# Ten target tiles of layer 1 by indirect DMA and 32-column one-hot products, in a two-layer graph network

### What does this kernel compute?

```python
h = relu(layernorm(x))
agg = segment_sum(edge_attr, dst) / max(count, 1)          # layer 0
x = x + (relu(concat([agg, h]) @ W1 + b1) @ W2 + b2)
h = relu(layernorm(x))
summed = segment_sum(h[src], dst)                          # layer 1
deg = max(segment_sum(1, dst), 1)
out = x + h @ w_self.T + b_self + (summed / deg) @ w_neigh.T
```

### What does the change do?

Layer 1's target tiles are split: tiles 10 to 48 go through couples and dense products as before, tiles 0 to 9 ("near") do not. `htab` is also stored to `table` in memory. For a near tile, four windows of 32 nodes have ten chunks of 128 edge slots each; GpSimd fetches the 128 rows of a chunk (1 KB each) by one indirect DMA, 20 to a burst, two bursts to a tile, into one buffer `near`. A chunk's rows are multiplied with a one-hot of 32 columns into the window's strip of PSUM bank 7. One near tile is done with every four dense tiles. The bias is added in `result`, no longer on GpSimd, and both weight products go into one sum.

```diff
+    GB = 5
+    GT = 2 * GB
+    DB = CB - GB
+    DT = TN - GT
+    NK = DB // KB
+    GW = 32
+    GC = 10
+    GR = 2 * (P // GW) * GC
+    GHALF = GC * (P // GW) // 2
+    BURSTS = 2 * GT
...
# sync: the table's stores
+            def store_h1(i, q):
+                u = 2 * i + q
+                sp.wait_ge(s_tab[q], i + 1)
+                sp.dma_start(table[bass.ds(2 * u * P, 2 * P), :].rearrange("(t p) d -> p t d", p=P),
+                             htab[:, bass.ds(2 * u, 2), :]).then_inc(n_table, 16)
...
# gpsimd: edge slots, then the rows
-            for b in range(CB):
+            for b in range(DB):
...
+            for b in range(GB):
+                for k, v in enumerate((dst, src)):
+                    pool.indirect_dma_start(gidx[0:GR, k, b, :], None, v.rearrange("(e a) -> e a", a=1),
+                                            bass.IndirectOffsetOnAxis(ap=gstart[:, b:b + 1], axis=0)).then_inc(s_near, 16)
...
-                def add_bs(t):
-                    pool.wait_ge(s_h1, t + 1)
-                    v = tile_of(xr, t)
-                    pool.tensor_tensor(v, v, bsbc[:, :], ALU.add).then_inc(s_bs, 1)
-
-                loop(pool, add_bs, 0, TN)
+                pool.wait_ge(n_table, 16 * U)
+                pool.wait_ge(s_nearsrc, 1)
+                for n in range(BURSTS):
+                    if n > 0:
+                        pool.wait_ge(s_burst, n)
+                    for k in range(GHALF):
+                        pool.indirect_dma_start(near[:, k, :], None, table,
+                                                bass.IndirectOffsetOnAxis(ap=nearsrc[:, n * GHALF + k:n * GHALF + k + 1],
+                                                                          axis=0)).then_inc(s_rows, 16)
...
# tensor: products of both kinds, the sums of the near tiles, the order of a tile
+            def products(m, into):
+
+                pe.wait_ge(s_trs, m + 1)
                 for k, w in enumerate((wns, wss)):
                     for h in range(DH):
...
+                        ins = pe.matmul(into[:, 0:D], bothT[:, (2 * k + h) * P:(2 * k + h + 1) * P], w[:, h, :],
+                                        start=(k == 0 and h == 0), stop=(k == 1 and h == DH - 1))
...
+            def near_sums(n, half, before):
+
+                if before is not None:
+                    pe.wait_ge(s_res, before)
+                pe.wait_ge(s_rows, 16 * GHALF * (n + 1))
+                pe.wait_ge(s_onenear, n + 1)
+                for k in range(GHALF):
+                    w = k % (P // GW)
+                    ins = pe.matmul(bank[7][w * GW:(w + 1) * GW, :], onenear[:, k, :], near[:, k, :],
+                                    start=(half == 0 and k < P // GW), stop=(half == 1 and k >= GHALF - P // GW))
+                ins.then_inc(s_burst, 1)
...
+                    if isinstance(i, int) and i == 0 and c < 2:
+                        pe.wait_ge(s_nearsrc, 1)
+                    else:
+                        pe.wait_ge(s_res, m - (c < 2))
                     for s in range(ST):
                         if not last:
                             couples(t + 1, s)
                         ins = dense(t, par, cut[s], cut[s + 1])
...
+                        if not first:
+                            if s == 2:
+                                transposes(m - (c == 0))
+                            if s == 4:
+                                products(m - (c == 0), bank[5 - par])
+                            if c == 0 and s == 5:
+                                transposes(m)
+                            if c == 0 and s == 6:
+                                products(m, bank[7])
                     ins.then_inc(s_dense, 1)
+                    if c % 2 == 1:
+                        near_sums(2 * i + c // 2, c // 2, 5 * i if later(i) and c == 1 else None)
...
+                tile(DT // 4, 0)
+                tile(DT // 4, 1)
+                tile(DT // 4, 2, last=True)
+                m = 5 * (DT // 4) + 2
+                near_sums(BURSTS - 1, 1, None)
+                transposes(m)
+                products(m, bank[4])
+                transposes(m + 1)
+                products(m + 1, bank[7])
...
# vector: the one-hots of a burst
+                def one_near(n):
+                    if later(n):
+                        dve.wait_ge(s_burst, n)
+                    dve.tensor_tensor(onenear, iota16[:, 0:GW].unsqueeze(1).broadcast_to([P, GHALF, GW]),
+                                      nearkey[:, bass.ds(n * GHALF, GHALF)].unsqueeze(2).broadcast_to([P, GHALF, GW]),
+                                      ALU.is_equal).then_inc(s_onenear, 1)
```

More of the change, by code:

```diff
@@ L90, in gnn_kernel @@
     assert TF % XL == 0 and XPARTS < H0[0] and FE == 64 and NP >= N + WIN and 2 * P >= NEED * LAG
-    assert TN % 4 == 1 and T == TN + 1 and CB % KB == 0 and CB == U and BC * KEYS <= 512
-    assert KEY0 == BESIDE + 1 and CB // KB == 5 and E < 2 ** 24
+    assert DT % 4 == 3 and DT // 4 + 1 == GT and T == TN + 1 and DB % KB == 0 and CB == U and BC * KEYS <= 512
+    assert KEY0 == BESIDE + 1 and NK == 4 and E < 2 ** 24 and GR <= P and GB * GR <= 512
     ctx = ExitStack()
@@ L121, in gnn_kernel @@
         invT = sb("invT", [P, T], F32)
-        relT = sb("relT", [P, G, CH], F32)
+        wide = sb("wide", [P, 5 * HID + 2 * GB * SL + G * CH], F32)
+        relT = wide[:, 5 * HID + 2 * GB * SL:].rearrange("p (g c) -> p g c", c=CH)
         base = sb("base", [1, G], I32)
         flag = sb("flag", [1, 2], I32)
-        kreg = sb("kreg", [P, 2, CB, SL], I32)
+        kreg = sb("kreg", [P, 2, DB, SL], I32)
         pairs16 = kreg[:, :, :, :].rearrange("p k b s -> p (k b s)").bitcast(F16).rearrange(
             "p (k j d) -> p k j d", k=2, d=2)
-        w1a = sb("w1a", [P, HID], F32)
-        w1b = sb("w1b", [P, DH, HID], F32)
-        w2s = sb("w2s", [P, HB, D], F32)
+        w1a = wide[:, 0:HID]
+        w1b = wide[:, HID:3 * HID].rearrange("p (h n) -> p h n", h=DH)
+        w2s = wide[:, 3 * HID:5 * HID].rearrange("p (h n) -> p h n", h=HB)
+        gidx = wide[:, 5 * HID:5 * HID + 2 * GB * SL].bitcast(I32).rearrange("p (k b s) -> p k b s", k=2, b=GB)
+        gidxf = wide[:, 5 * HID:5 * HID + 2 * GB * SL].rearrange("p (k b s) -> p k b s", k=2, b=GB)
+        near = wide[:, 0:GHALF * D].bitcast(F16).rearrange("p (k d) -> p k d", d=2 * D)
         wns = sb("wns", [P, DH, D], F32)
@@ L146, in gnn_kernel @@
         tiles_before = sb("tiles_before", [T, CB], F32)
-        node0 = sb("node0", [P, CB], F32)
+        below_windows = sb("below_windows", [P, 2, GR], F32)
+        node0 = sb("node0", [P, DB], F32)
+        gchunk = sb("gchunk", [GR, 5], F32)
+        gchunki = sb("gchunki", [GR, 1], I32)
+        gnode0 = sb("gnode0", [GR, GB], F32)
+        gstart = sb("gstart", [GR, GB], U32)
+        gshift = sb("gshift", [GR, GB], F32)
         oreg = sb("oreg", [P, 2, KB * SL], F32)
@@ L185, in gnn_kernel @@
         bothT = hbuf[:, 1, :, :].rearrange("p k d -> p (k d)")
-        finished = [hbuf[:, 0, q, :] for q in range(2)]
+        finished = [hbuf[:, 0, q, :] for q in range(2)] + [h0buf[:, 0, :]]
+        neigh16 = more[:, :, :].rearrange("p a s -> p (a s)")
+        onenear = neigh16[:, 0:GHALF * GW].rearrange("p (k w) -> p k w", w=GW)
+        nearkey = neigh16[:, KB * SL:KB * SL + GB * GR]
+        nearsrc = aggn[:, :, :].rearrange("p q n -> p (q n)").bitcast(U32)[:, 0:GB * GR]
         space = kreg[:, :, :, :].rearrange("p k b s -> p (k b s)")
@@ L276, in gnn_kernel @@
         s_h1 = sem("s_h1")
-        s_bs = sem("s_bs")
+        s_near = sem("s_near")
+        s_nearin = sem("s_nearin")
+        s_neartr = sem("s_neartr")
+        s_nearsrc = sem("s_nearsrc")
+        s_rows = sem("s_rows")
+        s_onenear = sem("s_onenear")
+        s_burst = sem("s_burst")
         s_trp = sem("s_trp")
@@ L427, in _, with store_two, result, five @@
                 load_any(GF, last_edge_rows)
-            with sp.If(in_places(sp)):
[L431 to L442, removed]
+            def store_h1(i, q):
[3 more added lines that the diff above has]
+                             htab[:, bass.ds(2 * u, 2), :]).then_inc(n_table, 16)
+            def store_two(i):
+                store_h1(i, 0)
+                store_h1(i, 1)
+            loop(sp, store_two, 0, U // 2)
+            store_h1(U // 2, 0)
+            with sp.If(in_places(sp)):
+                def result(t, m, q, n=P):
+                    sp.wait_ge(s_res, m + 1)
+                    sp.dma_start(out[bass.ds(t * P, n), :], finished[q][0:n, :]).then_inc(s_out[q], 16)
+                def five(i):
+                    for c in range(4):
+                        result(GT + 4 * i + c, 5 * i + c, c % 2)
+                    result(i, 5 * i + 4, 2)
+                loop(sp, five, 0, DT // 4)
+                m = 5 * (DT // 4)
+                result(TN - 3, m, 0)
+                result(TN - 2, m + 1, 1)
+                result(TN - 1, m + 2, 0, REST)
```

(210 more changed lines are left out.)

52 lines of the change are left out of this document (18 added, 34 removed).

### What does the profiler show before the change?

The page is one execution under the profiler, slowest core; times in us unless marked ns, Lnnn a source line. Parts: engine busy times, 40 slices in busy tenths (PEclk is TensorE's granted clock), DMA queues, the critical chain, the costliest instruction groups (busy, mean ns, idle before and its releaser), DMA issues.

```text
span 1347.5 us, 33456 instructions
## 1 busy us (share of the span) xinstructions
PE 1265.7 (94%) x12199; PEld 992.7 (74%) x12199; DVE 867.4 (64%) x1828; ACT 567.0 (42%) x1042; POOL 127.4 (9%) x148
## 2 busy tenths in 40 slices
PE   2869999999998879599999999999999999999997
PEld 2868888888887658477777777777777777777775
DVE  3546666566665456877677777767777766676772
ACT  3662232333322224544444444544444444444452
POOL 2001110110101660000000000000000000000000
PEclk9879999999998979699999999999999999999999
DMA  3985444333441110000000000000000000000000
GB/s 110 302 253 170 126 125 130 119 118 121 125 122 44 46 46 1 1 5 9 9 12 8 8 8 8 8 8 8 12 8 8 8 8 8 8 12 8 8 8 12
DMA packets 46778, 72.58 MB, mean 54 GB/s; under 512 B 5764, under 2 KB 19544, under 8 KB 46722
## 3 DMA queue, kind: packets, MB, share of 16 engines
q1 hardware_dynamic: 45122, 68.57, 16.6%
q0 software_dynamic: 1600, 3.28, 0.9%
HBM read 65.43 MB, written 6.40 MB: 53 GB/s over the span
## 4 chain that ended last, share of the span: by engine, by line
PE 87%; DMA 3%; DVE 3%; ACT 2%; another core or an unknown queue 2%; issue 2%; DVEq 1%; SPq 0%; ACTq 0%
PE bank L998 39%; PE couples L816 13%; PE couples L991 10%; PE bank L1019 6%; PE bank L849 6%; PE bank L839 5%; PE bank L837 3%; PE bank L1009 2%; DMA hreg<-in_dst_dram 1%; DMA kreg<-in_edge_attr_dram 1%; PE couples L808 1%; DMA xr<-in_x_dram 1%; PE couples L839 1%; DVE hids L1377 1%
## 5 line engine op out<-in xcount | busy, mean ns | idle before, releaser
L998 PE MATMUL bank<-hreg,areg 128*128 128x512 f16 x2401 | 588.4, 382 | 0.0
L1377 DVE TENSOR_TENSOR hids<-iota,kreg 128x1024 bf16<-128x1024 f16 (+1 forms) x784 | 465.3, 640 | 111.9 <-PE couples L991 110.3
L712 ACT ACTIVATE areg<-couples 128x784 bf16<-128x784 f32 x392 | 323.1, 824 | 396.7 <-PE couples L991 396.7
L998 PEld LDWEIGHTS bank<-hreg,areg 128*128 128x128 bf16 x2401 | 309.5, 144 | 121.9 <-issue 1.1
L816 PEld LDWEIGHTS couples<-oreg,kreg 128*64 128x64 f32 x3232 | 207.6, 144 | 42.9 <-issue 31.6
L816 PE MATMUL couples<-oreg,kreg 128*64 128x48 f32 x3232 | 219.3, 229 | 18.4 <-DMA kreg<-in_edge_attr_dram 10.1
L991 PEld LDWEIGHTS couples<-hids 128*128 128x128 bf16 x3136 | 184.4, 99 | 69.1 <-DVE hids L1377 4.5
L991 PE MATMUL couples<-hids 128*128 128x98 bf16 x3136 | 208.1, 209 | 4.5 <-DVE hids L1377 3.3
L817 PE MATMUL couples<-oreg,ones 128*64 128x48 bf16 x1616 | 200.7, 213 | 0.0
L817 PEld LDWEIGHTS couples<-oreg,ones 128*64 128x64 bf16 x1616 | 167.9, 109 | 0.0
L1153 DVE TENSOR_TENSOR oreg<-iota,relT 128x384 f32<-128x384 f32 x202 | 114.8, 569 | 4.6 <-issue 4.4
(11 more groups left out here) (124 smaller groups left out, 919.3 us busy)
## 6 DMA issues: line engine op xcount, KB each, us to landing
kreg<-in_edge_attr_dram SPq DMA_DIRECT2D x202, 256.0 KB, 2.9
xr<-in_x_dram SPq DMA_DIRECT2D x6, 1024.0 KB, 7.3
out_dram<-hbuf SPq DMA_DIRECT2D x48, 128.0 KB, 1.7
hreg<-in_dst_dram SPq DMA_DIRECT2D x1, 512.0 KB
w1b<-in_L_gnn_W_dram SPq DMA_DIRECT2D x1, 512.0 KB, 7.3
w2s<-in_L_gnn_W_dram SPq DMA_DIRECT2D x1, 512.0 KB, 7.5
kreg<-in_dst_dram,startu POOLq DMA_INDIRECT x25
kreg<-in_src_dram,startu POOLq DMA_INDIRECT x25
```

Of the source, the lines that this page charges most:

```text
L712: act.activation(step.rearrange("p (a k) -> p a k", a=2), cpl[s % 2][:, :, 0:BC * KEYS], ACT.Copy).then_inc(s_adj, 1)
L998: ins = pe.matmul(bank[4 + par], adj[:, par, :, h], htab[:, h, :], start=(h == 0), stop=(h == TN - 1))
L1377: ins = dve.tensor_tensor(o[:, q, :, :].rearrange("p c (v d) -> p c v d", d=2), iota16[:, 0:size].rearrange("p (v d) -> p v d", d=2).unsqu ...
```

### How fast was the old version?

| | before |
|---|---|
| time, median of 3 runs | 1349.5 us (1348.33 to 1352.53) |
| profiled execution: its time, its span | 1349.28 us, 1347.5 us |
| PE busy | 1265.7 us (94%) |
| PE weight loads (PEld) busy | 992.7 us (74%) |
| DVE (VectorE) busy | 867.4 us (64%) |
| ACT (ScalarE) busy | 567.0 us (42%) |
| POOL (GpSimd) busy | 127.4 us (9%) |
| granted TensorE clock, mean | 0.969 |
| chain of waits: PE's share | 87% |
| DMA: moved | 72.58 MB |

### Faster or slower?

New time over old: 1.2015, so slower.

| | before | after |
|---|---|---|
| time, median | 1349.5 us (1344.15 to 1352.98, 10 runs) | 1629.0 us (1607.71 to 1636.63, 10 runs) |
| ratio, 95% interval | 1 | 1.2015 [1.1965, 1.2064] |
| profiled execution: its time, its span | 1349.28, 1347.5 us | 1637.96, 1636.2 us |
| PE busy | 1265.7 us (94%) | 1283.6 us (78%) |
| DVE busy | 867.4 us (64%) | 780.4 us (48%) |

What follows compares the result with a forecast made beforehand. TensorE was taken to set layer 1's pace. Dropped dense tiles −157.7, transposes and products +21.7, 400 matmuls +35, end stall +14, second chain behind it +4, key work −2: −85 us, about 1265 us, range 1235 to 1330.

Steps and rivals of the forecast that it cites:

- 27 us, which fits into the two dense tiles (31.5) between bursts: Layer 1, GpSimd: a burst of 20 gathers takes 27 us, hidden behind two dense tiles of TensorE lasting 31.5 us.
- The sum itself: Whole kernel: −157.7 + 21.7 + 35 + 14 + 4 − 2 = −85 us, giving about 1265 us.
- the 35 taken: Near tiles' 400 matmuls of 512 columns on TensorE: 35 us; 87 one after another, 22 if wholly overlapped.
- The stall at the end: End of layer 1: only one dense tile without couples (about 13 us) covers the last burst, a stall of 14 us.
- the forecast's pieces: TensorE in layer 1: a dense target tile lasts 15.77 us; a near tile's transposes and products take 2.17 us.
- The way to slower that was named: Gathers slow beside VectorE's one-hots: 1.85 us each, 39 a burst, ending near 1380 us; slower had chance 0.10.

### Why was the prediction wrong?

The forecast was 1265 us (1235 to 1330), with a chance of 0.10 for slower; measured were 1629.

**The step that failed: "27 us, which fits into the two dense tiles (31.5) between bursts".** A burst is the 20 gathers (indirect DMAs) that fetch the rows for half a near tile; two dense tiles, which are counted as before, run between two bursts' sums. The forecast priced a gather by GpSimd's own time and took the other engines to run on beside it at their old pace; what gathers cost the others was put at nothing. The 27 us were right: a gather every 1.25 us. The 31.5 us were not: beside a burst two dense tiles took 52 to 57 us in 16 of 18 cases.

**The main cause: while GpSimd issues indirect DMAs one after another, the other engines' signals reach each other late and TensorE's instructions start late.** The trace shows the signals: ScalarE's copy of the counts starts 0.04 us after the TensorE matmuls that make them (`couples`) when no burst runs, and 3.1 to 10.8 us after them where they end 5.6 us into a burst (18 of 18). With the same number of 128 KB transfers into the same buffer as plain DMAs of fixed rows, which no longer fetch the neighbours, the kernel took 1261.0 us from SyncE (ratio to before 0.9353 [0.9311, 0.9394]) and 1260.67 us from GpSimd itself, and from GpSimd no copy was more than 0.17 us late. The indirect form thus costs (1.2015 − 0.9353) × 1350 = 359 us: it turns a gain of 87 us into a loss of 272, by the two ratios. With 512-byte rows it took 1625.79 us, and with consecutive rows and with 64 indices instead of 128 it was 1.196 and 1.210 times the kernel before on the same chip. So bytes, scatter and length of the list hardly matter; how many are issued does. With ten instead of twenty in a burst it was 1.008 times the kernel before, a quarter of the loss for half the gathers, so a fixed price for each gather doesn't explain it. That run halved both the total and the number in a row; what the two are worth apart isn't shown.

**The sum itself came close by errors that cancelled.** With the plain DMAs 1261 us were measured, and 1265 had been forecast. The 20 sums of a burst took 1.19 us, 0.06 us a matmul where a full-width one took 0.218: matmuls into four different strips of 32 PSUM rows do overlap, 3.7 times. The 400 cost 24 us, 11 less than the 35 taken. The Trainium skill ("TensorE: Matmul & The Clock Gate", Why this matters for your kernels) gives 2.38 times for three strips; the trace agrees in kind and shows more with four. The stall at the end was forecast at 14 us, and in the changed kernel the last sums waited 14.01 us; with the plain DMAs of SyncE, whose bursts are issued faster, they waited 0.74, so 13 of the 359 us are this stall and not late signals. Against these 24 us, four dense tiles with one near tile took 69.8 us with the plain DMAs (36.9 and 32.9), where the forecast's pieces make 67.6 (four dense tiles 63.08, transposes and products 2.17, sums as measured 2.38). Over the 39 dense tiles that makes some 20 us, an estimate. So the forecast without late signals is near the measured 1261 us in part by luck.

**The way to slower that was named didn't happen.** It had the gathers slow down beside VectorE's one-hots; they kept their 1.25 us, and TensorE waited for their rows only once, at the end.

**The profile before had shown it.** The kernel before issues 50 indirect DMAs between 433 and 503 us, ten at a time. The waits of the kernel before in that stretch:

```profile
DVE xr L1175 <- remote: 16.9, 3, 7.8
...
ACT hids L580 <- remote: 12.9, 4, 4.9
PEld couples L839 <- issue: 9.0, 11, 1.2
```

These are the same waits without a cause, on the same engines; from 425 to 505 us "another core or an unknown queue" was 28.6% of the chain and "issue" 16.0%. Before 425 us and after 510 us no wait of that kernel is called "remote". The prediction used that stretch only for the gathers' pace.

**Still open:** by which path inside the chip an indirect DMA delays the others. The traces show what doesn't matter, and that GpSimd spends 0.95 us on one, against 0.53 on a plain DMA. VectorE needn't be part of it: the signals from TensorE to ScalarE were late too. Whether gaps between the gathers would avoid the delay wasn't tried, nor fewer and longer indirect DMAs.

### What carries over to other kernels?

Before work is moved to indirect DMAs, look at what the other engines do while the kernel already issues some: waits with no cause ("remote", "an unknown queue", "issue") on several engines at once are a price that no busy time shows. Count indirect DMAs, not their bytes or indices, and keep runs of them short where a tuned pipeline passes signals every microsecond; that short runs are cheaper rests on one run here. When a whole pipeline slows beside transfers, the same transfers as plain DMAs of fixed rows tell in one run whether it is the bytes or the form.

### What was not expected of the hardware?

- A run of indirect DMAs on GpSimd's queue delays signals among TensorE, VectorE and ScalarE: two that were sent 5.6 us after the first gather came 10.8 us late with twenty gathers to a burst and 5.7 us late with ten. TensorE's own instructions were down to one in 0.70 us. The Trainium skill ("SBUF — State Buffer", Who interferes with whom) says, of SBUF's ports, that a DMA never contends with a compute engine and that PE and ACT never wait on anyone. With the plain DMAs from GpSimd these traces agree (no copy of ScalarE more than 0.17 us late); with the indirect form ScalarE waited 313.6 us without a visible cause, so the rule can't be read as "a DMA costs the engines nothing". Whether a port is behind it no run here shows.
- The stalls also cost clock: between 637 and 657 us the granted clock averaged 0.66 to 0.71, between the two levels (1.2 and 2.4 GHz), and it was 1.00 in the stretch before, with TensorE fully busy. The first matmuls after the stall still ran at the lower level: six dense matmuls took 2.56 us (start at 659.12) instead of 1.31. Over the whole kernel TensorE was busy for 1283.6 us with the gathers and for 1158.5 with the plain DMAs of SyncE, for the same 11,475 matmuls.
- Halving an indirect DMA's list saved GpSimd only 0.05 us of 0.95.
